# Perceiver cross-attention front: x in its own transfer, the second context chunk by halves, and another order of ScalarE's work

### What does this kernel compute?

```python
def cross(q, ctx, Wq, bq, Wk, bk, Wv, bv, Wo, bo):      # 16 heads of 16; q: 64 x 256, ctx: 1601 x 256 per core
    qh, kh, vh = heads(q @ Wq + bq), heads(ctx @ Wk + bk), heads(ctx @ Wv + bv)
    attn = softmax(qh @ kh.T / 4)
    return merge(attn @ vh) @ Wo + bo

x = x + cross(layernorm(x), ctx, ...)                    # the part in which the change acts
x = x + latent_and_local_attention(layernorm(x))         # two small attentions over 64 tokens
x = x + top1_of_8_experts(layernorm(x))
```

### Which lines change?

The transfer of Wq loses the identity and x, which come in a transfer of their own (192 KB) behind the second context chunk. The second chunk comes in two transfers, is rounded in two instructions and subtracted in two; the first key product of it waits only for the first half. VectorE takes the statistics of x behind the subtraction of the second chunk. ScalarE makes `x_scale` behind the rounding of the third chunk, rounds the fourth chunk one item earlier, and puts `k_all(2)` and the rounding of Wv behind the queries.

```diff
-            load_context(1)
+            for c in range(DC):
+                sp.dma_start(raw_chunk(1)[:, c], io["ctx1"][:, c * (CUT[2] - CUT[1]):(c + 1) * (CUT[2] - CUT[1])]).then_inc(
+                    half_loaded[c], 16)
+            sp.dma_start(with_x[:], io["with_x"]).then_inc(x_loaded, 16)
             load_context(2)
-            sp.dma_start(with_wq[:], io["with_wq"]).then_inc(wq_loaded, 16)
+            sp.dma_start(flat(wq), io["wq"]).then_inc(wq_loaded, 16)
...
             def turn_x():
-                pe.wait_ge(wq_loaded, 16)
+                pe.wait_ge(x_loaded, 16)
...
             def project_k(c, n):
-                pe.wait_ge(hi_ready, n + 1)
+                if n == 1 and c == 0:
+                    pe.wait_ge(half_ready, 1)
+                else:
+                    pe.wait_ge(hi_ready, n + 1)
...
                     for e in range(DC):
+                        if (c, n, j, e) == (0, 1, 0, 1):
+                            pe.wait_ge(hi_ready, n + 1)
...
             def split_hi(n):
-                act.wait_ge(ctx_loaded[n], 16)
-                act.activation(ctx_hi[:, :, cols(n)], raw_chunk(n), ACT.Copy).then_inc(hi_ready, 1)
+                if n == 1:
+                    for c in range(DC):
+                        act.wait_ge(half_loaded[c], 16)
+                        act.activation(ctx_hi[:, c, cols(n)], raw_chunk(n)[:, c], ACT.Copy).then_inc((half_ready, hi_ready)[c], 1)
+                else:
+                    act.wait_ge(ctx_loaded[n], 16)
+                    act.activation(ctx_hi[:, :, cols(n)], raw_chunk(n), ACT.Copy).then_inc(hi_ready, 1)
...
                     if item == ("K", 1, 0):
+                        keep_k_all(0)
                         split_hi(2)
-                    elif item == ("K", 1, 1):
                         act.wait_ge(mv_ready, 1)
                         inv_sqrt(x_scale[:], x_log[:], mv[0:NQ, 0, 1:2], x_scaled, 1.0, eps(0, NQ))
-                    elif item == ("K", 0, 2):
+                    elif item == ("K", 1, 1):
+                        keep_k_all(1)
                         split_hi(3)
-                    elif item == ("K", 1, 2):
-                        act.wait_ge(wv_loaded, 16)
-                        act.activation(wv_hi[:], wv[:], ACT.Copy).then_inc(wvhi_ready, 1)
+                    elif item == ("K", 1, 3):
+                        keep_k_all(3)
                 elif item[0] == "Q":
                     keep_q()
+                    keep_k_all(2)
+                    act.wait_ge(wv_loaded, 16)
+                    act.activation(wv_hi[:], wv[:], ACT.Copy).then_inc(wvhi_ready, 1)
...
                 elif item == ("K", 0, 0):
                     split_lo(1)
+                    dve.wait_ge(x_loaded, 16)
+                    layer_stats(x_in, 0, NQ)
+                elif item == ("K", 1, 0):
                     dve.wait_ge(wk_loaded, 16)
                     keep_k_lo(0, 0)
-                elif item == ("K", 1, 0):
                     split_lo(2)
-                    dve.wait_ge(wq_loaded, 16)
-                    layer_stats(x_in, 0, NQ)
```

More of the change, by code:

```diff
@@ L128, in sem @@
             return ctx.enter_context(nc.semaphore(name))
-        with_wk, with_wq = sb("with_wk", [P, DC * D + C_ROPE]), sb("with_wq", [P, DC * D + P + D])
+        with_wk, with_x = sb("with_wk", [P, DC * D + C_ROPE]), sb("with_x", [P, P + D])
+        wq = sb("wq", [P, DC, D])
         late = sb("late", [P, C_END - C_ROPE])
@@ L135, in const @@
             return with_wk[:, DC * D + a:DC * D + b] if b <= C_ROPE else late[:, a - C_ROPE:b - C_ROPE]
-        wk, wq = (t[:, 0:DC * D].rearrange("p (c n) -> p c n", c=DC) for t in (with_wk, with_wq))
-        ident, x_in = with_wq[:, DC * D:DC * D + P], with_wq[:, DC * D + P:DC * D + P + D]
+        wk = with_wk[:, 0:DC * D].rearrange("p (c n) -> p c n", c=DC)
+        ident, x_in = with_x[:, 0:P], with_x[:, P:P + D]
         x_bo, bo_row = (sb(n, [P, D]) for n in ("x_bo", "bo_row"))
@@ L220, in perceiver @@
         late_loaded = sem("late_loaded")
+        x_loaded = sem("x_loaded")
+        half_loaded, half_ready = [sem(f"half_loaded{c}") for c in range(DC)], sem("half_ready")
         wq_loaded, wk_loaded, wv_loaded = sem("wq_loaded"), sem("wk_loaded"), sem("wv_loaded")
@@ L373, in _ @@
             pool.wait_ge(bo_loaded, 16)
-            pool.wait_ge(wq_loaded, 16)
+            pool.wait_ge(x_loaded, 16)
             pool.tensor_tensor(x_bo[:], x_in[:], bo_row[:], ALU.add).then_inc(xbo_ready, 1)
@@ L780, in keep_k_hi, with keep_k_all @@
                                bias=bk_col[:, c:c + 1]).then_inc(khi_ready[c][n], 1)
-                if c:
-                    act.activation(k_all[:, at], kv_bank(("K", c, n))[:, 0:at.stop - at.start], ACT.Identity,
-                                   bias=bk_col[:, c:c + 1]).then_inc(kall_ready, 1)
+            def keep_k_all(n):
+                at = cols(n)
+                act.activation(k_all[:, at], kv_bank(("K", 1, n))[:, 0:at.stop - at.start], ACT.Identity,
+                               bias=bk_col[:, 1:2]).then_inc(kall_ready, 1)
             def keep_v(j):
@@ L899, in split_lo @@
             def split_lo(n):
-                dve.wait_ge(hi_ready, n + 1)
-                dve.tensor_tensor(ctx_lo[:, :, cols(n)], raw_chunk(n), ctx_hi[:, :, cols(n)].bitcast(F32),
-                                  ALU.subtract).then_inc(lo_ready, 1)
+                if n == 1:
+                    for c in range(DC):
+                        if c:
+                            dve.wait_ge(hi_ready, n + 1)
+                        else:
+                            dve.wait_ge(half_ready, 1)
+                        ins = dve.tensor_tensor(ctx_lo[:, c, cols(n)], raw_chunk(n)[:, c], ctx_hi[:, c, cols(n)].bitcast(F32),
+                                                ALU.subtract)
+                else:
+                    dve.wait_ge(hi_ready, n + 1)
+                    ins = dve.tensor_tensor(ctx_lo[:, :, cols(n)], raw_chunk(n), ctx_hi[:, :, cols(n)].bitcast(F32),
+                                            ALU.subtract)
+                ins.then_inc(lo_ready, 1)
             def split_q():
@@ L1159 @@
     shared = {
-        "wv": by_rows(of("L0_xattn_Wv")),
+        "wq": by_rows(of("L0_xattn_Wq")), "wv": by_rows(of("L0_xattn_Wv")),
         "wo": by_rows(of("L0_xattn_Wo")), "bo": of("L0_xattn_bo"),
@@ L1189 @@
                   for n in range(NCH)}
-        with_wq = np.concatenate([by_rows(of("L0_xattn_Wq")), np.eye(P), np.concatenate([x[b], x[b]], 0)], 1)
-        per_core.append({**shared, **chunks, "with_wq": np.ascontiguousarray(with_wq, np.float32)})
+        with_x = np.concatenate([np.eye(P), np.concatenate([x[b], x[b]], 0)], 1)
+        per_core.append({**shared, **chunks, "with_x": np.ascontiguousarray(with_x, np.float32)})
     nc = bacc.Bacc("TRN2", target_bir_lowering=False, num_devices=CORES)
```

### What did one profiled run look like?

The page is one execution under the profiler, slowest core; times in us unless marked ns, Lnnn a source line. Parts: engine busy times, 40 slices in busy tenths (PEclk is TensorE's granted clock), DMA queues, the critical chain, the costliest instruction groups (busy, mean ns, idle before and its releaser), DMA issues.

```text
span 93.4 us, 2470 instructions; the slowest of 8 cores (91.8 to 93.4 us)
## 1 busy us (share of the span) xinstructions
PE 83.7 (90%) x1032; PEld 59.1 (63%) x1032; DVE 50.7 (54%) x106; ACT 39.9 (43%) x93; POOL 32.6 (35%) x54
## 2 busy tenths in 40 slices
PE   5969996967999999999998999988989999899970
PEld 1338875845889897987867889653545363535420
DVE  0343666397479514777779999454522343225910
ACT  5026777834243248357217458113741272124020
POOL 7000000089999006696614995200300240012000
PEclk9999999999999999999999999999999999999997
DMA  1989998999720000000000000000000000000001
GB/s 14 237 226 333 272 326 211 317 238 281 260 91 0 0 0 0 7 0 7 0 7 0 4 14 0 7 0 0 0 7 0 0 0 0 7 0 0 0 0 28
DMA packets 2811, 6.76 MB, mean 72 GB/s; under 512 B 296, under 2 KB 1520, under 8 KB 2672
## 3 DMA queue, kind: packets, MB, share of 16 engines
q1 hardware_dynamic: 2800, 6.60, 25.1%
HBM read 6.53 MB, written 0.07 MB: 71 GB/s over the span
## 4 chain that ended last, share of the span: by engine, by line
PE 66%; DVE 11%; ACT 7%; DMA 5%; issue 4%; POOL 3%; SPq 0%; POOLq 0%; DVEq 0%
PE banks L465 11%; PE banks L551 8%; PE banks L451 8%; PE banks L406 5%; PE banks L565 5%; DMA raw<-ctx_dram 5%; PE banks L738 4%; PE banks L587 4%; PE banks L547 3%; PE banks L721 2%; DVE maxima L932 2%; PE banks L710 2%; PE banks L517 2%; POOL k_lo L351 2%; PE banks L674 2%
## 5 line engine op out<-in xcount | busy, mean ns | idle before, releaser
L386 POOL TENSOR_TENSOR p_sum<-probs 128x256 f32<-128x256 f32 x22 | 15.9, 753 | 12.6 <-ACT probs L822 10.9
L932 DVE TENSOR_REDUCE maxima<-banks 128x2 f32<-128x896 f32 (+4 forms) x11 | 15.1, 1370 | 8.4 <-PE banks L517 5.1
L822 ACT ACTIVATE probs<-banks 128x512 f32<-128x512 f32 (+1 forms) x28 | 13.7, 573 | 12.7 <-PE banks L551 12.7
L406 PE MATMUL banks<-ident_b 128*128 128x512 bf16 x39 | 11.3, 382 | 0.0
L465 PE MATMUL banks<-wv_hi,ctx_hi 128*128 128x256 f32 (+1 forms) x26 | 7.8, 299 | 0.6 <-POOL wv_lo L357 0.6
L551 PE MATMUL banks<-qb_hi,k_lo 64*128 64x256 f32 (+1 forms) x52 | 7.9, 277 | 0.0
L551 PE MATMUL banks<-qb_hi,k_hi 64*128 64x256 f32 (+1 forms) x52 | 7.9, 276 | 0.0
L551 PE MATMUL banks<-qb_lo,k_hi 64*128 64x256 f32 (+1 forms) x52 | 7.9, 277 | 0.0
L565 PE MATMUL banks<-probs,v 128*32 128x128 f32 (+1 forms) x208 | 7.5, 276 | 0.4 <-ACT probs L822 0.2
L465 PE MATMUL banks<-wv_lo,ctx_hi 128*128 128x256 f32 (+1 forms) x26 | 7.3, 282 | 0.0
L788 ACT ACTIVATE v<-banks 128x512 f32<-128x512 f32 (+1 forms) x7 | 4.0, 569 | 7.8 <-PE banks L465 7.7
(11 more groups left out here) (176 smaller groups left out, 167.2 us busy)
## 6 DMA issues: line engine op xcount, KB each, us to landing
ew<-expert_w_dram SPq DMA_DIRECT2D x1, 2048.0 KB, 16.1
raw<-ctx_dram SPq DMA_DIRECT2D x2, 448.0 KB, 6.5
raw<-ctx_dram SPq DMA_DIRECT2D x1, 450.0 KB, 9.5
with_wq<-with_wq_dram SPq DMA_DIRECT2D x1, 448.0 KB, 8.5
lqkv<-l_wqkv_dram SPq DMA_DIRECT2D x1, 384.0 KB, 10.5
with_wk<-with_wk_dram SPq DMA_DIRECT2D x1, 263.5 KB, 3.1
raw<-ctx_dram SPq DMA_DIRECT2D x1, 256.0 KB, 4.4
wv<-wv_dram SPq DMA_DIRECT2D x1, 256.0 KB, 9.8
```

The source lines that it names most:

```text
L386: pool.tensor_tensor(p_sum[n // 2 % PS][w][:], at[:, 0], at[:, 1], ALU.add).then_inc(psum_ready, 1)
L406: pe.matmul(idle, what[:], what[:].unsqueeze(1).to_broadcast([P, 4, P]), start=True, stop=True)
L822: act.activation(probs[s % PR][w][0:r, 0:n].rearrange("p t m -> p (t m)"), s_banks(s)[w][0:r, 0:n * 2 * P], ACT.Exp, scale=DH ** -0.5).the ...
L932: dve.tensor_reduce(out, src[:, :, 0:at.stop - at.start], AX.X, ALU.max).then_inc(m_taken, 1)
```

### How long did it take before?

| what | before |
|---|---|
| median of the timed runs | 94.56 us |
| the profiled execution, time and span of the slowest core | 95.2 us, 93.4 us |
| TensorE busy | 83.7 us, 90% |
| VectorE, ScalarE, GpSimd busy | 50.7, 39.9, 32.6 us |
| granted TensorE clock, all cores | 0.99 to 1.00 |
| DMA busy share, 6 to 22.5 us of the span | 0.88 to 1.10 |
| X (turn of x) starts on TensorE | 14.92 us |
| first rough scores M(0, 0), second M(0, 1) | 19.69 us, 21.44 us |
| first value product V(0) | 22.50 us |
| from 22.5 to 30 us, TensorE busy | 7.50 of 7.50 us |

### What did the forecast say?

The prediction took TensorE to bound the kernel: xn's wait gone and queries sooner, partly given back, would start the values 1.5 us earlier, so 94.56 - 1.5 = 93.1 us, with a range of 92.5 to 94.0 us.

### What happened to the run time?

Change in run time: -1.1%.

The changed kernel takes 93.69 us in the median of 4 runs (93.31 to 94.99), against 94.55 us before (94.53 to 94.70). The ratio is 0.989, with a 95% interval from 0.984 to 0.994, so about 1.0 us less (0.6 to 1.5 us).

The account below looks back on a forecast made before the run.

Parts of the forecast that it names:

- What TensorE saves in the front reaches the end: Behind the first value product TensorE runs without a gap, so 1.5 us saved ahead of it should shorten the whole time.
- Halving the second chunk brings little: At the second chunk's first key product, K(0, 1): little gain, as two filler matmuls stay ahead of it in TensorE's program.
- The wait of 1.0 us for xn, the normalized x, goes: Before X on TensorE: xn follows k_lo(0, 1) at about 13.1 us instead of 14.4, so the 1.0 us wait vanishes.
- strongest way to the other side: Third chunk lands over 1.5 us later, TensorE's gap moves ahead of K(0, 2), about 94.9 us; chance of slower 0.06.
- Queries sooner, and part of it given back: M(0, 0) starts 1.6 us earlier than 19.7 us; M(0, 1), held by the first maxima, only at 20.6 against 21.4.
- The sum: First value product V(0) moves from 22.5 to about 21.0 us, and 1.5 us reaches the end, giving 93.1 us.
- three waits: TensorE's stands in the front: xn 1.0 us, q_low 0.9 us, wv_lo 0.6 us; some 2.8 us with 0.3 before M(0, 1).

### Why was the prediction right, and which term of it was too large?

**Main cause.** The kernel is faster by 1.0 us (ratio 0.989, interval 0.984 to 0.994) because TensorE stands less ahead of the value products, in two stretches that two parts of the change shorten each by itself: the wait of 1.0 us for the normalized x fell to 0.3 us, and the waits of 0.9 us for q_low and 0.6 us for wv_lo gave way to one of 0.8 us for the first maxima. In the median of the 8 cores TensorE's idle time from 4 us to the first value product fell from 3.30 to 2.11 us, with the same busy time. With ScalarE taking the queries ahead of k_all(2) and the rounding of Wv, and nothing else, the stretch from the turn of x on TensorE to the first value product fell from 7.58 us (7.55 to 7.59 over the cores) to 7.02 us (7.00 to 7.03), and the kernel ran at 0.994 of the time before (0.990 to 0.998). With x in a transfer apart and its scale made early, and nothing else, the turn of x started 0.67 us earlier in the median (3.13 to 3.27 us behind the start of the third chunk's rounding, in place of 3.91 to 4.95), and that stretch stayed at 7.58 us (median); the kernel ran at 0.993 (0.989 to 0.997). The product, 0.987, agrees with the changed kernel.

**What TensorE saves in the front reaches the end: right.** The first value product moved from 22.50 to 21.25 us on the slowest core, and one of the last steps of the chain of waits is still 1.25 us earlier.

**Halving the second chunk brings little: right.** The changed kernel with that chunk whole took 93.34 us (ratio 0.985, interval 0.975 to 0.995), and the changed kernel itself has 0.989 (0.984 to 0.994). The first product of the chunk starts about 1 us earlier with halves (7.67 us against 8.62 us in the median), but the turn of x comes no sooner (13.35 against 13.21 us), as it hangs on the third chunk. The reason given, two filler matmuls that stay ahead of this product in TensorE's program, was only a part of it: before the change, six of eight cores also waited there for the rounding of the chunk, 0.25 to 1.25 us, and the halves did cut that.

**The wait of 1.0 us for xn, the normalized x, goes: this is the step that was mis-sized.** It shrank to 0.3 us, and the turn of x moved by 0.67 us on the slowest core and 0.61 us in the median of the cores. The prediction put xn at 13.1 us, right behind a k_lo(0, 1) at the 12.51 us that it had before. In the trace k_lo(0, 1) starts at 13.11 us and xn at 13.71 us. VectorE subtracts the third chunk ahead of k_lo(0, 1), and that chunk now comes behind the 192 KB of x, on DMA engines that are 0.9 to 1.0 busy. Its rounding started at 11.12 us on the slowest core (9.97 before), 10.21 us in the median (9.66 before). All eight cores now wait for the landing there, 0.31 to 2.20 us; before, seven of eight did not, so the landing itself was put off by at least the 0.55 us between the medians. From the start of the rounding to the turn of x it takes 3.13 to 3.14 us on every core: 11.12 + 3.13 = 14.25 us. That this landing holds the turn was shown by putting the 256 KB of Wq ahead of it too: rounding 1.20 us later, turn of x 1.19 us later, and most of the gain gone (ratio 0.999, with part of it from the clock; 0.997 from the runs of both kernels in which no core fell below a clock of 0.99). The Trainium skill, "DMA: Bandwidth & Descriptors", section "Queues, rings and completion order", says that the descriptors of one ring are consumed in their order there; the runs agree, since the third chunk is rounded 0.8 us later with x ahead of it than with x behind it (10.21 and 9.41 us), and 1.2 us later again with Wq ahead too (medians). The prediction did name a later third chunk, as its strongest way to the other side, but only past 1.5 us; below that it put the cost at nothing, and a smaller delay took a third of the 1.0 us.

Neither of two other orders had the missing 0.3 us back. With x behind the third chunk the rounding came 0.8 us earlier and the turn of x 0.1 us, for VectorE then stood for x, 1.21 us on core 0 (ratio 0.989). With k_lo(0, 0) also put ahead of that wait, the turn came at 13.53 us in the median, no earlier than the 13.35 us of the changed kernel.

**Queries sooner, and part of it given back: right.** From the turn of x to the first rough scores the trace has 4.02 us for 4.77 us on the slowest core, a gain of 0.75 us where 0.6 us was forecast. It is given back ahead of the second rough scores, 6.59 us from the turn for 6.52, through the new wait of 0.8 us for the first maxima, behind k_lo(0, 3). From the second rough scores to the first value product TensorE then takes 0.41 us for 1.06 us, as the wait of 0.6 us for wv_lo, the rest of Wv that GpSimd makes, is gone. In all that is 7.58 - 7.00 = 0.58 us.

**The sum.** Forecast were 1.0 us ahead of the turn of x and 0.5 us behind it; the slowest core has 0.67 + 0.58 = 1.25 us, and the times give 1.0 us (0.6 to 1.5). The time of 93.69 us lies in the range of 92.5 to 94.0 us, 0.6 us above the 93.1 us named. That the sum can be read off the slowest core, core 7 before and after, is in part luck. Before, it made the keys of the first chunk at the rate of the low clock (last section), about 0.6 us more than core 4; after, its third chunk was rounded 0.9 us later than in the median. From 4 us to the first value product its TensorE was idle as long as before (3.20 and 3.19 us) and busy for 1.26 us less. In the median of the cores the idle time did fall, by 1.2 us. The prediction's three waits were also not all: a fourth, 0.8 us for the rounding of the first chunk, stands at the start of the front.

**What stays open.** How much of the difference between the 1.25 us of the trace and the 1.0 us of the times is chance, with four runs and a landing that varies by core, was not separated. Nor was it whether the halves, which shorten TensorE's stand ahead of the second chunk, make a fall of the clock rarer: on one chip there was a core at a clock of 0.982 or less in nine of 13 runs of the kernel before and in one of five of the changed kernel with x behind the third chunk and k_lo(0, 0) first, and no run changes the halves alone often enough to tell (with the second chunk whole in the changed kernel, none of four runs had such a core).

### What carries over to other kernels?

When a wait goes away, the next bound is the engine's own order: list what stands ahead of the instruction in its queue, and for each the transfer that it needs, at its new place in a full DMA queue: here k_lo(0, 1), which started 0.6 us later. A small transfer moved ahead pays only as far as what it pushes back has slack. Where two parts of a change act on different stretches, the time from one fixed instruction to another, core by core, tells them apart to 0.05 us here, where the whole time of the same part, with nine runs, has an interval of 0.8 us.

### What was not expected of the hardware?

- **After a stand of 1.2 us and more a core's clock can fall, which cost another 0.8 to 1.5 us.** With Wq ahead of the third chunk, four of eight cores fell to the 1.2 GHz level between 14 and 16 us of the span and stayed there until about 18 us, at a granted clock of 0.50 to 0.52 in the mean of 15 to 18 us. They had stood 1.21 to 1.52 us ahead of K(0, 2), and from the turn of x to the first value product they took 8.45 to 8.58 us in place of 7.03. The order of Wq is not needed for it. In the kernel before with the queries first, core 3 stood 1.57 us ahead of K(0, 1), the clock was 0.50 from 11 to 14 us, and the turn of x came at 14.94 us, where core 4, which started K(0, 1) within 0.06 us of it, had it at 14.11 us. A long stand makes the fall possible, not certain: of the other four cores with Wq ahead two had stood 1.12 and 1.22 us, and core 7 of the changed kernel stood 1.68 us, all without a fall. What decides between them these runs don't show. Two rows of this core 3, at the stand and at the low clock:

```profile
8.82 0.68 PE L451 MATMUL banks<-ctx_hi,wk_hi 128*128 128x448 f32 x2 [1.57 <-ACT ctx_hi L768]
...
11.79 0.95 PE L451 MATMUL banks<-ctx_lo,wk_hi 128*128 128x448 f32 x2
```

  The Trainium skill, "TensorE: Matmul & The Clock Gate", section "What's actually happening", says that the gate has these two levels, 1.2 and 2.4 GHz; the rows agree, with 0.50 and 1.00.
- **The granted clock can read 1.00 while matmuls start as far apart as at the low level.** On core 7 of the kernel before the clock reads 1.00 from 6 to 9 us, yet the pairs of 256 columns of K(0, 0) and K(1, 0) start 0.42 to 0.43 us apart; after, on the same core, they start 0.23 to 0.25 us apart. The factor of 1.8 is the one between pairs of 448 columns at a granted clock of 0.50 (0.75 us apart, core 3 above) and at 1.00 (0.41 to 0.42 us). It explains why this core was the slowest before: it started the rounding of the third chunk when core 4 did (9.97 and 9.98 us), K(0, 2) 0.62 us later (12.56 and 11.94 us) and the turn of x 0.63 us later (14.92 and 14.29 us), and its span is 0.6 us longer. Two rows of the kernel before and two of the changed kernel:

```profile
6.87 0.63 PE L451 MATMUL banks<-ctx_hi,wk_lo 128*128 128x256 f32 x2
...
7.29 0.63 PE L451 MATMUL banks<-ctx_lo,wk_hi 128*128 128x256 f32 x2
```

```profile
5.65 0.40 PE L463 MATMUL banks<-ctx_hi,wk_lo 128*128 128x256 f32 x2
5.89 0.40 PE L463 MATMUL banks<-ctx_lo,wk_hi 128*128 128x256 f32 x2
```
